# Sums of expert products moved to accumulating DMAs, and reciprocal deviations moved from ScalarE to GpSimd

**Trace summary.** The page is one execution under the profiler, slowest core; times in us unless marked ns, Lnnn a source line. Parts: engine busy times, 40 slices in busy tenths (PEclk is TensorE's granted clock), DMA queues, the critical chain, the costliest instruction groups (busy, mean ns, idle before and its releaser), DMA issues.

```text
span 428.2 us, 10938 instructions; the slowest of 8 cores (425.3 to 428.2 us)
## 1 busy us (share of the span) xinstructions
PE 398.4 (93%) x2729; PEld 262.5 (61%) x2729; DVE 386.0 (90%) x1499; ACT 339.3 (79%) x1074; POOL 359.7 (84%) x572
## 2 busy tenths in 40 slices
PE   5998798799999999999999999999999999989982
PEld 4676576667766666666666666666665655544420
DVE  4369779999999999999999999999989999888877
ACT  3366755578889898888888889888888877977983
POOL 6457634749999899999998999998889888989984
PEclk9999989999999999999999999999999999999998
DMA  5522201000011111111111011000000000010011
GB/s 166 92 65 66 58 15 48 25 2 28 26 49 52 49 51 52 51 50 51 51 51 43 10 51 51 26 26 27 25 28 27 26 26 27 25 52 25 26 50 49
DMA packets 11185, 18.40 MB, mean 43 GB/s; under 512 B 1267, under 2 KB 3059, under 8 KB 11124
## 3 DMA queue, kind: packets, MB, share of 16 engines
q1 hardware_dynamic: 10980, 17.51, 13.4%
q10 hardware_dynamic: 144, 0.20, 0.2%
HBM read 9.31 MB, written 8.39 MB: 41 GB/s over the span
## 4 chain that ended last, share of the span: by engine, by line
PE 68%; DVE 11%; ACT 7%; issue 7%; POOL 6%; DVEq 0%; ACTq 0%; POOLq 0%
PE pq L466 10%; PE px L512 10%; PE px L514 9%; PE px L513 9%; PE t L378 8%; PE t L429 5%; DVE acc L1054 4%; ACT prod L654 3%; PE t L384 3%; POOL xn L753 2%; DVE st L903 1%; PE pk L415 1%; PE px L466 1%; PE pq L401 1%; PE pq L403 1%
## 5 line engine op out<-in xcount | busy, mean ns | idle before, releaser
L654 ACT ACTIVATE prod<-px,gate 128x128 f32<-128x128 f32 x512 | 148.6, 395 | 13.8 <-PE px L514 12.7
L1054 DVE SCALAR_TENSOR_TENSOR acc<-px,gate,acc 128x128 f32<-128x128 f32 x312 | 107.2, 343 | 1.8
L512 PE MATMUL px<-we_h,x2h 128*128 128x512 f16 x256 | 96.9, 379 | 5.4 <-DVE acc L1054 3.0
L514 PE MATMUL px<-we_h,x2l 128*128 128x512 f16 x256 | 97.0, 379 | 0.0
L513 PE MATMUL px<-we_l,x2h 128*128 128x512 f16 x256 | 97.0, 379 | 0.0
L805 POOL TENSOR_TENSOR prod<-prod 128x1280 f32<-128x1280 f32 (+1 forms) x31 | 86.2, 2780 | 4.7 <-ACT prod L654 4.7
L753 POOL TENSOR_SCALAR xn<-xa,nmean,rs 128x128 f32<-128x128 f32 x128 | 55.4, 448 | 20.9 <-ACT rs L608 20.9
L770 POOL TENSOR_SCALAR xn<-x,nmean,rs 128x128 f32<-128x128 f32 x128 | 55.4, 447 | 0.2 <-ACT rs L608 0.2
L466 PE MATMUL pq<-mix,qt 128*128 128x256 f32 x224 | 54.3, 385 | 0.0
L813 POOL TENSOR_TENSOR prod<-prod 128x640 f32<-128x640 f32 (+1 forms) x31 | 46.0, 1483 | 0.1
L1054 DVE SCALAR_TENSOR_TENSOR acc<-px,gate,x 128x128 f32<-128x128 f32 x104 | 36.1, 347 | 10.5 <-PE px L514 9.9
(11 more groups left out here) (169 smaller groups left out, 971.5 us busy)
## 6 DMA issues: line engine op xcount, KB each, us to landing
xa<-in_x SPq DMA_DIRECT2D x32, 256.0 KB, 2.7
out<-acc SPq DMA_DIRECT2D x31, 256.0 KB, 2.0
prod<-in_L_ffn_expert_w SPq DMA_DIRECT2D x1, 512.0 KB
out<-acc SPq DMA_DIRECT2D x2, 128.0 KB, 1.7
wq<-in_L_conv_w_qkv ACTq DMA_DIRECT2D x1, 192.0 KB, 3.6
wo<-in_L_conv_w_out SPq DMA_DIRECT2D x1, 64.0 KB, 4.6
bo<-in_L_conv_b_out SPq DMA_DIRECT2D x1, 64.0 KB, 6.1
ln_s<-in_L_conv_ln_scale SPq DMA_DIRECT2D x1, 64.0 KB, 9.3
```

Source lines behind the costliest of these rows:

```text
L512: mm(bank, hi, we_h[:, w], start=True, stop=False)
L514: mm(bank, lo, we_h[:, w], start=False, stop=True).then_inc(S["exps" if half else "expv"], 1)
L654: last = af(prod[:, m % 2, e, tile_of(t)], unit_bank(m, 2 * t + 1)[:, e * P:(e + 1) * P], ACT.Copy, scale=gate[:, m % 2, t, HALF + e:HALF ...
L1054: v.scalar_tensor_tensor(out=a, in0=unit_bank(m, 2 * t)[:, e * P:(e + 1) * P], scalar=gate[:, m % 2, t, e:e + 1], in1=x2[:, m % X2, tile_o ...
```

**Timings so far.**

| what | us |
|---|---|
| median of 3 runs | 428.9 |
| the profiled execution, its time | 429.99 |
| its span on the slowest core | 428.2 |
| PE matmul busy | 398.4 (93%) |
| DVE busy | 386.0 (90%) |
| POOL busy | 359.7 (84%) |
| ACT busy | 339.3 (79%) |
| ACT in `rlog` and `rexp`: lines 601 and 608 (line 599 is not in this) | 9.9 + 13.2 |

**Computes.**

```python
x = x + conv(ln_c(x))          # linear attention over the tokens of an image, with its own layer norm
t = to_tokens(x)
# ffn(ln_t(t)): every token goes through its best 2 of 8 experts
router_probs = softmax(x @ router_w + router_b)
top_p, top_i = top_k(router_probs, 2)
top_p = top_p / sum(top_p)
expert_out = einsum('bnd,edc->bnec', x, expert_w) + expert_b
gathered = take_along_axis(expert_out, top_i[..., None], axis=2)
t = t + einsum('bnk,bnkc->bnc', top_p, gathered)
# each layer norm: (v - m) / sqrt(var + eps), over 128 channels
```

**Patch.** The three sums of a group's products become DMAs that add to their target, issued by GpSimd, for groups 0 to 28 (group 31 stays on DVE, 29 and 30 on GpSimd's own additions). `prod` has 3 buffers in place of 2; `sum3` and `y` come one slot later, and so does the store. `variances` and `deviations` on GpSimd take the place of `rstd_log` and `rstd_exp` on ScalarE: a scaling, then a power of -0.5. In the order tables `rlog` and `rexp` come last on POOL; the tables of the other phases change in the same way as the one shown.

```diff
+SUMMED_BY_DMA = 29
+PR = 3
...
-    sum3=16, pairs=16, ysum=16, y=16, store=17, finish=15,
+    pairs=16, ysum=16, sum3=17, y=17, store=18, finish=15,
...
     "main": dict(
...
-        act=("qtc hi1 kexp prod.0 e2p hi2 lo2 qexp prepare ke shrink prod.1 nmean rlog rexp cn prod.2 cnt e2 prod3 prod.3"),
-        pool=("qn prepare xn1 xn2 gb pairs gc ysum gate sum3 y gap"),
+        act=("qtc hi1 kexp prod.0 e2p hi2 lo2 qexp prepare ke shrink prod.1 nmean cn prod.2 cnt e2 prod3 prod.3"),
+        pool=("qn prepare xn1 sum3 y xn2 gb gc pairs gate ysum gap rlog rexp"),
...
-        prod = sb("prod", [P, 2, HALF, (T + 1) * P])
+        prod = sb("prod", [P, PR, HALF, (T + 1) * P])
...
+        def wait_y(eng, m):
+
+            if m < 0:
+                return
+            if summed_by_dma(m):
+                eng.wait_ge(y_in[m % 2], 16 * (m // 2 + 1))
+            else:
+                eng.wait_ge(S["y"], m - SUMMED_BY_DMA + 1)
...
-            def rstd_log(n):
...
-                if n < M:
-                    last = af(lnv[:, 0:T], st[:, n % 2, 0:T, 2], ACT.Ln, bias=eps[:, 0:1], scale=1.0 / P)
...
-            def rstd_exp(n):
...
-                af(rs[:, n % 2, moments(n)], lnv[:, moments(n)], ACT.Exp, bias=ln_xs[:, 0:1], scale=-0.5).then_inc(S["rs"], 1)
...
                 if t == 0:
-                    at_least(act, S["y"], m - 1)
+                    wait_y(act, m - PR)
...
+            def variances(n):
+
+                for step in ("st1", "st3", "st2"):
+                    at_least(pool, S[step], stats_done(step, n))
+                if n < M:
+                    last = gp.tensor_scalar(lnv[:, 0:T], st[:, n % 2, 0:T, 2], 1.0 / (P * XS * XS), 1e-6 / (XS * XS), ALU.mult, ALU.add)
+                if n >= LAG["st3"]:
+                    last = gp.tensor_scalar(lnv[:, T:3 * T], st[:, n % 2, T:3 * T, 2], 1.0 / (P * XS * XS), 1e-5 / (XS * XS), ALU.mult, ALU.add)
+                last.then_inc(S["lnv"], 1)
+
+            def deviations(n):
+
+                pool.wait_ge(S["lnv"], n + 1)
+                used_moments(pool, n - 2, "xn1", "xn2", "x2")
+                gp.tensor_tensor(rs[:, n % 2, moments(n)], lnv[:, moments(n)], minus_half[:, moments(n)], ALU.pow).then_inc(S["rs"], 1)
...
                 pool.wait_ge(S["prod"], m * T + T)
                 at_least(pool, S["prod3"], sum3_before(m + 1))
+                if summed_by_dma(m):
+                    gp.dma_start(prod[:, r, 0:2, groups], prod[:, r, 2:4, groups], accum_op=ALU.add).then_inc(pairs_in, 16)
+                    return
                 gp.tensor_tensor(prod[:, r, 0:2, groups], prod[:, r, 0:2, groups], prod[:, r, 2:4, groups], ALU.add).then_inc(S["pairs"], 1)
...
-                pool.wait_ge(S["pairs"], m + 1)
+                if summed_by_dma(m):
+                    pool.wait_ge(pairs_in, 16 * (m + 1))
+                    gp.dma_start(prod[:, r, 0, groups], prod[:, r, 1, groups], accum_op=ALU.add).then_inc(ysum_in, 16)
+                    return
+                pool.wait_ge(S["pairs"], m - SUMMED_BY_DMA + 1)
                 gp.tensor_tensor(prod[:, r, 0, groups], prod[:, r, 0, groups], prod[:, r, 1, groups], ALU.add).then_inc(S["ysum"], 1)
...
                 pool.wait_ge(S["acc"], accs_before(m + 1))
                 at_least(pool, S["sum3"], sum3_before(m + 1))
-                pool.wait_ge(S["ysum"], m + 1)
-                gp.tensor_tensor(acc[:, m % 4, :], acc[:, m % 4, :], prod[:, m % 2, 0, 0:T * P], ALU.add).then_inc(S["y"], 1)
+                if summed_by_dma(m):
+                    pool.wait_ge(ysum_in, 16 * (m + 1))
+                    at_least(pool, y_in[m % 2], 16 * (m // 2))
+                    gp.dma_start(acc[:, m % 4, :], prod[:, m % PR, 0, 0:T * P], accum_op=ALU.add).then_inc(y_in[m % 2], 16)
+                    return
+                pool.wait_ge(S["ysum"], m - SUMMED_BY_DMA + 1)
+                gp.tensor_tensor(acc[:, m % 4, :], acc[:, m % 4, :], prod[:, m % PR, 0, 0:T * P], ALU.add).then_inc(S["y"], 1)
```

More of the change, by code:

```diff
@@ L70 @@
         pe=("kt x1t prepare"),
-        act=("hi1 rlog nmean rexp prepare"),
-        pool=("prepare xn1"),
+        act=("hi1 nmean prepare"),
+        pool=("prepare xn1 rlog rexp"),
         dve=("st1.0 st1.1 bound prepare lo1"),
@@ L76 @@
         pe=("prepare cv cturn mixp ket kt x1t ctx"),
-        act=("prepare kexp ke nmean rlog cnt cn shrink hi1 rexp"),
-        pool=("xn1 prepare"),
+        act=("prepare kexp ke nmean cnt cn shrink hi1"),
+        pool=("xn1 prepare rlog rexp"),
         dve=("rk st1.0 st1.1 mix prepare bound lo1 csum cm"),
@@ L82 @@
         pe=("prepare kt ket x1t cturn q ctx cv mixp"),
-        act=("kexp ke rlog nmean hi1 prepare shrink cnt cn rexp"),
-        pool=("xn1 prepare"),
+        act=("kexp ke nmean hi1 prepare shrink cnt cn"),
+        pool=("xn1 prepare rlog rexp"),
         dve=("st1.0 st1.1 prepare mix rk bound qmax qsub csum cm lo1"),
@@ L88 @@
         pe=("cturn ket prepare mixp cv kt x1t q ctx"),
-        act=("cn shrink kexp qexp nmean rlog hi1 rexp ke cnt prepare"),
-        pool=("prepare xn1"),
+        act=("cn shrink kexp qexp nmean hi1 ke cnt prepare"),
+        pool=("prepare xn1 rlog rexp"),
         dve=("st1.0 rk st1.1 prepare qmax bound qsub cm lo1 qsum csum mix qr"),
@@ L94 @@
         pe=("q x1t ket kt ctx qt cturn prepare mixp cv"),
-        act=("shrink kexp hi1 ke rlog qexp rexp nmean cn cnt qtc prepare"),
-        pool=("xn1 qn prepare"),
+        act=("shrink kexp hi1 ke qexp nmean cn cnt qtc prepare"),
+        pool=("xn1 qn prepare rlog rexp"),
         dve=("st1.0 lo1 st1.1 qmax mix bound csum rk qsum cm qr qsub prepare"),
@@ L100 @@
         pe=("x1t kt q mixp cturn ket o ctx qt cv prepare"),
-        act=("cn kexp hi1 qexp shrink prepare ke rlog cnt nmean rexp qtc"),
-        pool=("xn1 prepare qn"),
+        act=("cn kexp hi1 qexp shrink prepare ke cnt nmean qtc"),
+        pool=("xn1 prepare qn rlog rexp"),
         dve=("st1.0 lo1 cm prepare qmax mix rk qsum st1.1 qr bound st3.0 st3.1 qsub csum"),
@@ L106 @@
         pe=("q mixp cv cturn qt ket x1t o kt ctx prepare"),
-        act=("kexp qexp shrink qtc ke prepare cn hi1 nmean rlog cnt rexp"),
-        pool=("prepare qn xn1"),
+        act=("kexp qexp shrink qtc ke prepare cn hi1 nmean cnt"),
+        pool=("prepare qn xn1 rlog rexp"),
         dve=("rk st1.0 x2.0 x2.1 qmax x2.2 x2.3 prepare st1.1 st2.0 qsum st2.1 qr mix lo1 st3.0 st3.1 qsub cm bound csum "
@@ L113 @@
         pe=("qt q mixp kt x1t prepare cturn x2t o cv ket sub2 rout ctx"),
-        act=("qexp kexp qtc shrink hi1 cn hi2 lo2 cnt ke rlog nmean e2 prepare rexp"),
-        pool=("qn xn1 xn2 gap prepare"),
+        act=("qexp kexp qtc shrink hi1 cn hi2 lo2 cnt ke nmean e2 prepare"),
+        pool=("qn xn1 xn2 gap prepare rlog rexp"),
         dve=("st1.0 x2.0 qmax x2.1 x2.2 rk x2.3 qsum st2.0 bound st1.1 st2.1 lo1 lo2 st3.0 st3.1 top qr cm topi qsub "
@@ L120 @@
         pe=("kt cv qt prepare x1t q x2t mixp o ket sub2 rout cturn ctx"),
-        act=("kexp prepare qexp qtc e2p hi1 shrink hi2 lo2 cn ke cnt nmean rlog e2 rexp"),
-        pool=("qn xn1 xn2 gb prepare gc gate gap"),
+        act=("kexp prepare qexp qtc e2p hi1 shrink hi2 lo2 cn ke cnt nmean e2"),
+        pool=("qn xn1 xn2 gb prepare gc gate gap rlog rexp"),
         dve=("x2.0 x2.1 cm x2.2 qsum bound x2.3 r2 st1.0 st2.0 st2.1 st1.1 lo1 qmax lo2 st3.0 rk st3.1 top qr qsub "
@@ L137 @@
             "cturn experts.3.0 rout experts.3.1 cv"),
-        act=("shrink kexp qtc prepare prod.0 ke hi2 qexp e2p prod.1 lo2 cn prod.2 cnt rlog nmean rexp prod3 prod.3 e2"),
-        pool=("qn xn2 pairs gb ysum gc sum3 prepare gate y gap"),
+        act=("shrink kexp qtc prepare prod.0 ke hi2 qexp e2p prod.1 lo2 cn prod.2 cnt nmean prod3 prod.3 e2"),
+        pool=("qn sum3 y xn2 gb gc pairs prepare gate ysum gap rlog rexp"),
         dve=("x2.0 weigh.0.0 x2.1 weigh.0.1 x2.2 x2.3 lo2 weigh.0.2 mix st2.0 weigh.0.3 weigh.1.0 qmax weigh.1.1 qsub "
@@ L146 @@
             "experts.3.1"),
-        act=("prod.0 e2p hi2 prod.1 lo2 prod.2 rlog prepare nmean rexp prod3 prod.3 e2"),
-        pool=("xn2 pairs prepare gb ysum gc sum3 gate y gap"),
+        act=("prod.0 e2p hi2 prod.1 lo2 prod.2 prepare nmean prod3 prod.3 e2"),
+        pool=("sum3 y xn2 pairs prepare gb gc gate ysum gap rlog rexp"),
         dve=("x2.0 weigh.0.0 weigh.0.1 weigh.0.2 weigh.0.3 weigh.1.0 weigh.1.1 weigh.1.2 x2.1 weigh.1.3 x2.2 x2.3 prepare "
@@ L200, in metaformer_kernel @@
         st = sb("st", [P, 2, 3 * T, 3])
-        lnv = sb("lnv", [P, 3 * T])
+        lnv, minus_half = sb("lnv", [P, 3 * T]), sb("minus_half", [P, 3 * T])
         rs, nmean = sb("rs", [P, 2, 3 * T]), sb("nmean", [P, 2, 3 * T])
@@ L266, in metaformer_kernel @@
         y_out = [sem(f"s_y_out{r}") for r in range(4)]
+        pairs_in, ysum_in = sem("s_pairs_in"), sem("s_ysum_in")
+        y_in = [sem(f"s_y_in{r}") for r in range(2)]
         block = ctx.enter_context(nc.Block())
@@ L297, in accs_before, with summed_by_dma @@
```

(67 more changed lines are left out.)

**After the run.** Run time went up by 42.1%.

The changed kernel takes 610.1 us (median of 4 runs, 609.81 to 610.33) against 429.6 us for the kernel before in the same comparison: a ratio of 1.421, 95% interval 1.4175 to 1.4247. It is 42% slower. (One run of the kernel before, at 468.59 us, was a slow one and is not in the ratio; the other three took 428.77 to 430.31 us.)

A forecast was written before the change was run, and what follows sets the result against it. The prediction took DVE's busy time as the floor and POOL's order as the new lead: +1.2 us a slot less 0.7 idle, +0.5 to 0.6, about 16 us over 29 slots, giving 445 us, range 419 to 480.

The forecast's parts named there:

- the balance of GpSimd's slot: POOL's slot in the middle: 2.2 + 0.8 + 3.8 - 5.6 = +1.2 us, less 0.7 idle, so +0.5 to 0.6.
- DVE loses nothing to the change: From 150 to 360 us: shrinks about 3% at most; POOL leads if it grows beyond its 13.5 us of idle time.
- Three additions, 5.57 us, leave GpSimd in each slot: POOL, 29 slots: pair sum 2.80, product sum 1.50 and output sum 1.27 us removed, together 5.57 us a slot.
- Three issues at 0.75 us each: POOL, each slot: three DMA issues added, priced between 0.20 and 1.27 us, 2.2 us together.
- The first accumulation lands after 4.0 us and the second waits 3.8: POOL, each slot: 655 KB land after 4.0 us; only the 0.24 us gate lies between, so 3.8 us of waiting.
- Two scalings and the power, 0.8 us together: POOL, each slot: added work of 0.8 us, estimated from small operations of 0.20 to 0.24 us.
- The logarithm and exponential leave ACT, which is not what ends the wait: ACT: loses these two operations; no gain in time was credited for it.
- idle time of 0.7 us: POOL, each slot of about 11 us: about 0.7 us idle, subtracted from the added 1.2 us.
- The strongest way to the other side: Landings at 2.0 us, issues cheap as small operations: POOL relieved by 2 us a slot, stretch at 421 us; faster 0.20.

**Why the prediction was wrong.**

It forecast slower, 445 us, for a slot longer by half a microsecond; the kernel takes 610 us, with slots in the middle longer by about 6 us. The main cause of the measured outcome is that GpSimd (POOL in the profile), which works in order, was given two long stretches in each slot: the wait for the landing of the first accumulation, 116.7 us of idle time on GpSimd in the whole run, and the reciprocal deviations with a power of 2.29 us, behind that wait and ahead of VectorE's (DVE's) first step, `x2`, which waited 80.0 us for them. With the deviations back on ScalarE (ACT), and the first accumulation sent to a buffer that nobody reads so that the second need not wait for it, but every DMA still issued, the kernel took 438.7 us. The step of the forecast that failed is the balance of GpSimd's slot: +0.5 us by the forecast, +6.2 us measured. Its largest wrong term is the scalings and the power, put at 0.8 us and measured at 2.9.

- *"DVE loses nothing to the change, so this stretch can shrink by about 3% at most, and a POOL that grows by more than its 13.5 us of idle time takes the lead."* This held, and the useful half was the second: the middle of the changed kernel is set by GpSimd's order. From 150 to 360 us its work (131.4 us) and its waits (74.9 us) nearly fill the 210 us, and 62.0 us of the waits are for the landing. TensorE's (PE's) granted clock fell to 0.86 there, but only 7.0 us of GpSimd's waits are put down to VectorE or ScalarE and none to TensorE, so the clock can have added little.
- *Three additions, 5.57 us, leave GpSimd in each slot.* Right. With that wait away and the deviations on ScalarE, GpSimd's busy time from 150 to 360 us fell from 196.5 to 145.8 us, the three issues counted in, with the slots of before.
- *Three issues at 0.75 us each.* Nearly: 0.88 to 1.0 us. Short idle stretches come ahead of them, 0.54 us where an addition of GpSimd's own comes just before the output's accumulation and 0.22 us ahead of the first.
- *The first accumulation lands after 4.0 us and the second waits 3.8.* The mechanism was right, the size was off: 6.4 us, and a wait of 4.0 to 7.3 us in 18 of 28 cases, 5.7 and 5.0 in the two slots from 300 to 336 us. The estimate scaled up plain loads and stores; an accumulation of 256 KB alone took 3.4 us against 2.1 for the store. The Trainium skill's page "DMA: Bandwidth & Descriptors", section "Anatomy of one DMA — SWDGE (gpsimd) path", gives 2.0 us plus the bytes at 436 GB/s, which is an estimate of 3.5 us for the 655,360 bytes of the first accumulation; the trace's 6.4 us decides here. The same section of the Trainium skill says that a wait for a semaphore is done by the issuing sequencer ahead of the dispatch and not by the DMA engines; the trace agrees, the 116.7 us are GpSimd's.
- *Two scalings and the power, 0.8 us together.* The size failed: the power alone takes 2.29 us for 12 columns, 1.67 for 8, 1.02 for 4, so about 0.16 us for each further column; the whole step occupied GpSimd for 2.9 us of a slot, from 313.62 to 316.56 us in one of them. It was priced from small additions, which is no price for a power. With the power turned into a multiplication, and nothing else, the kernel took 556.5 us, 54 less.
- *"The logarithm and exponential leave ACT, which is not what ends the wait."* True of ScalarE, but the forecast put down no wait for the result at its new place. On ScalarE the deviations were made amid the slot, and before the change VectorE's `x2` is not among the waits at all; on GpSimd they stand last, and `x2` opens VectorE's next slot. This counts where GpSimd itself is not full, and the loss so starts before any accumulation. From 60 to 110 us GpSimd is busy for 29.3 of 50 us; it issues the first accumulation at 121.50 us, and the operation before that which waits for VectorE's top values (`gap`) comes at 113.08 us against 94.01, 19 us late already. The forecast, a sum over 29 slots, had no term for these. With the multiplication in place of the power the same `gap` came at 99.29 us: 13.8 of the 19 us go with the power, 5.3 stay with the rest of the move. (TensorE's granted clock from 60 to 100 us also rose, from 0.83 to 1.00, so a part of this may be the clock's.) With the additions back on GpSimd, so that no landing is waited for, and the deviations left there, the kernel still took 541.9 us; GpSimd was busy for 196.0 of 210 us in that run, which shows the cost of the added work and not of its place. No run put the deviations elsewhere in GpSimd's order, so what their place alone costs is not shown.

One slot of the middle, from the `gap` at 313.12 us to the next at 330.87, lasts 17.75 us and adds up: 11.5 before, less 5.6 for the additions, plus 2.7 for three issues, 2.9 for the deviations, 5.0 for the landing and 1.2 for the short waits ahead of the output's issue, the pair issue and the gate (0.54, 0.22, 0.45): 17.7. The sum in the prediction had no term for the short waits, took the landing and the deviations at 4.6 us and not at 7.9, and credited idle time of 0.7 us that, by this sum, was not there to be used. Of the 5.7 us that it lacked, 2.1 are the deviations, 1.2 the landing, 1.2 the short waits, 0.7 the idle time and 0.5 the issues. A half microsecond in the balance of large terms is no forecast; the range would have had to say so. That the direction came out as forecast was partly luck, as the balance was smaller than the error of most of its terms.

The strongest way to the other side, landings as quick as stores and cheap issues, missed too, but its core was shown: when the second accumulation does not wait for the first and the deviations are on ScalarE, the middle of the kernel runs at the pace of before, and no faster, since VectorE is full (203.8 of 210 us).

What stays open: how the 181 us between the two kernels split between the two causes. With the accumulations alone the kernel loses 108 us, with the power alone 112, and these share GpSimd's time, so no single split is shown. Moving the second accumulation by a slot, with all bytes and the power kept, gave back 66 us; the power taken out as well, another 46. With the second accumulation moved and the power kept, neither GpSimd nor VectorE was full (162.8 and 175.0 of 210 us), and a slot of 13.84 us held 3.2 us from VectorE's top values to the deviations on GpSimd, for which VectorE then waited. What TensorE's lower clock cost outside the middle is not shown either.

**What to carry to other kernels.**

A DMA that adds frees an engine of the addition but not of the wait, if the engine that issues it also waits for its landing in its own order: put a landing's worth of other work (here over 6 us for 640 KB) between an accumulation and the next step on its result; a move of that step to the next slot gave back 66 us here. Before a small operation moves to another engine, look at who waits for its result and what then stands in front of it in the new order; a 2 us step behind a 5 us wait costs both where the engine that does them sets the slot. And have a price for the operation itself: a power took 2.29 us here where a multiplication of the same shape took 0.21.

**What the hardware showed that was not expected.**

- GpSimd's power took about 0.16 us more for each further column of 128 float32 (1.02, 1.67, 2.29 us for 4, 8, 12 columns); ScalarE's exponential of 12 columns took 0.30 us.
- Accumulating DMAs within SBUF, with the DMA engines 73% busy, left PE, DVE and ACT as they were to 0.6 us in 210: 203.75 us of DVE work against 203.78, with the same count of instructions.
- A small operation on POOL right behind a DMA issue can be recorded as longer (`gap` 0.50 us and not 0.20), but it starts inside the issue's own record (at 313.12 us, while the issue ends at 313.38): the two records overlap, so their durations cannot be added up.
- TensorE's granted clock was 0.86 on average in the middle of the changed kernel (150 to 360 us), and its 128x512 matmuls on the expert weights took 438 to 456 ns there in the mean and not 379. With the wait between the accumulations taken away and the deviations on ScalarE, the clock was 1.00 and these matmuls took 379 ns again. PE was counted busy for 157.7 of 210 us in the first case and for 207.9 in the second.
